# Fused attention and mixture of experts on one core: a new order of the attention's side work, its loads and its last fetches

### Which function is being tuned?

```python
x = x + attn(layernorm(x))            # x: 16 batches x 256 tokens x 128
x = x + moe(layernorm(x))
def attn(x):                          # 16 heads of 8
    q, k, v = split_heads(x @ Wq.T), split_heads(x @ Wk.T), split_heads(x @ Wv.T)
    q_c = q - q.mean(-1, keepdims=True); k_c = k - k.mean(-1, keepdims=True)
    cov = einsum('bhqd,bhkd->bhqk', q_c, k_c) / d
    q_var = (q_c * q_c).sum(-1, keepdims=True) / (d - 1)      # k_var likewise
    var = einsum('bhqo,bhko->bhqk', q_var, k_var) / d
    out = softmax(cov + var, -1) @ v
    return merge_heads(out) @ Wo.T
def moe(x):                           # 4096 tokens, 8 experts of width 512, top 2
    vals, idx = top_k(softmax(x @ Wg), 2); weights = vals / (vals.sum(-1) + 1e-9)
    routed = sum over the two experts of weights * (silu(x @ W1[e] + b1[e]) @ W2[e] + b2[e])
    return routed + 0.1 * (silu(x @ Ws1 + bs1) @ Ws2 + bs2)
```

### What does the change do?

The first tokens are loaded in three parts (batches 0 to 2, 3 to 7, 8 to 15), ahead of the constants, and VectorE takes the moments of the third part and all scales but the first part's at the head of iteration 0. W1 is loaded in four parts in iterations 0 to 3, no longer as a whole in iteration 0. Only the spare rows of dq and dk are filled. The rows of Q and K are written at the end of iteration b-2, the loads of the second half come first in an iteration. The maxima of each half of the heads are split, transposed and sent on their own; heads are transposed back and divided eight at a time in place of four; the two variance products go to two column groups of TensorE, on 64 partitions; the expert choice moves to iteration b+4; GpSimd copies the token numbers from constants; the final fetches have eight buffers in place of four. The phases' places on the engines move with this.

```diff
+        CHUNKS = (0, 6), (6, 16), (16, NT)
...
-            return b, (k // 2 if k % 2 else None), lag
+            b, lag = (i - 1, 1) if u >= 2 else (i - 2, 2)
+            return b, (u // 2 - 1) % G if u % 2 == 0 else None, lag
         def run(eng, iteration, before=None):
...
-        shared_at = [(B + 1, u) for u in range(2, UNITS)] + [(B + 2, u) for u in (0, 1, 2, 4, 5)]
+        shared_at = [(B + 1, u) for u in range(1, UNITS)] + [(B + 2, u) for u in (1, 3, 5)] + [(B + 3, u) for u in (0, 2, 3)]
...
+                def load_x(n):
+                    at = slice(CHUNKS[n][0] // QT, CHUNKS[n][1] // QT)
+                    sp.dma_start(xb[:, at, :], tokens[:, at, :]).then_inc(x_in[n], 16)
+                load_x(0)
+                sp.dma_start(cst[:, :], consts).then_inc(s["c_in"], 16)
                 for n, w in enumerate((Wq, Wk, Wv, Wo)):
                     sp.dma_start(wraw[:, n, :], w).then_inc(s["w_in"], 16)
-                sp.dma_start(xb[:, at[1], :], tokens[:, at[1], :]).then_inc(x_in[1], 16)
+                load_x(1)
+                sp.wait_ge(s["fill_r"], 1)
+                for i in range(2):
+                    sp.dma_start(dq[i][:, 3 * D + 3:, :], pads[:, 2:, :]).then_inc(s["fill_out"], 16)
+                    sp.dma_start(dk[i][:, 3 * D + 3:, :], pads[:, 0:SPARE, :]).then_inc(s["fill_out"], 16)
+                load_x(2)
...
-                sp.wait_ge(s["fill_r"], 3)
-                for i in range(2):
-                    sp.dma_start(dq[i].rearrange("(g j) r t -> (j r) g t", g=G), fill[:, 0, :, :]).then_inc(s["fill_out"], 16)
-                    sp.dma_start(dk[i].rearrange("(g j) r t -> (j r) g t", g=G), fill[:, 0, :, :]).then_inc(s["fill_out"], 16)
-                sp.wait_ge(s["fill_out"], 64)
-                for i in range(2):
-                    sp.dma_start(dk[i][:, 3 * D + 3:3 * D + 5, :], fill[0:2 * H, 1, 0, :]).then_inc(s["fill_out"], 16)
...
-                def load_w1():
-                    sp.dma_start(w1f[:, 0:NE, :], W1.rearrange("e h f -> h e f")).then_inc(s["w1_in"], 16)
-                    sp.dma_start(w1f[:, NE, :], Ws1).then_inc(s["w1_in"], 16)
+                sp.wait_ge(s["fill_out"], 16 * 5)
+                def load_w1(n):
+                    for e in range(2 * n, 2 * n + 2):
+                        sp.dma_start(w1f[:, e, :], W1[e]).then_inc(s_w1_in[n], 16)
+                    if n == NE // 2 - 1:
+                        sp.dma_start(w1f[:, NE, :], Ws1).then_inc(s_w1_in[n], 16)
...
                     nxt = 1 - par
+                    if has(i, 0):
+                        load(i, par, 1)
+                    if has(i, 1):
+                        maxima(i - 1, nxt, 1)
                     if has(i, -1):
                         b = i + 1
+                        sp.wait_ge(s["var_lo_r"], b + 1)
+                        for side, dram, hi, lo in ((0, dq, 0, 2), (1, dk, 1, 0)):
+                            rows, of = dram[nxt][:, 3 * D:3 * D + 3, :], slice(ROWS * side, ROWS * side + H)
+                            sp.dma_start(rows[:, hi:hi + 2, :], var_hi[of, :].unsqueeze(1).to_broadcast([H, 2, S])).then_inc(s["vars_out"], 16)
+                            sp.dma_start(rows[:, lo, :], var_lo[of, :]).then_inc(s["vars_out"], 16)
+                        wait_apart(sp, s["passed"], (s["rows_out"], ROWS_OUT * (b + 1)), (s["vars_out"], VARS_OUT * (b + 1)))
+                        load(b, nxt, 0)
+                    if has(i, 0):
+                        maxima(i, par, 0)
+                    if has(i, -2):
+                        b = i + 2
                         wait_apart(sp, s["passed"], *((s_ld[half], LOADS * (b - 1)) for half in range(2)))
                         sp.wait_ge(s["qk_lo_r"], b + 1)
                         for dram, part, at, again in ((dq, 0, 1, 0), (dk, 2, 0, 2)):
-                            rows = dram[nxt][:, 0:3 * D, :].rearrange("h (d n) t -> h d n t", n=3)
+                            rows = dram[par][:, 0:3 * D, :].rearrange("h (d n) t -> h d n t", n=3)
                             sp.dma_start(rows[:, :, at:at + 2, :].rearrange("h d n t -> h d (n t)"),
                                          qk_parts[:, part:part + 2, :].rearrange("p n t -> p (n t)")).then_inc(s["rows_out"], 16)
...
-                run(sp, iteration, {0: load_w1, 2: lambda: load_w2(0, 2), 3: lambda: load_w2(2, 4), 4: lambda: load_w2(4, 6), 5: lambda: load_w2(6, NE), B - 2: load_last_w2})
+                run(sp, iteration, {0: lambda: load_w1(0), 1: lambda: load_w1(1), 2: lambda: (load_w1(2), load_w2(0, 2)), 3: lambda: (load_w1(3), load_w2(2, 4)), 4: lambda: load_w2(4, 6), 5: lambda: load_w2(6, NE), B - 2: load_last_w2})
...
                 def clear():
                     for i in range(2):
-                        last = nc.gpsimd.memset(ka[i][:, :, :, :], 0.0)
-                    last.then_inc(s["ka_zero"], 1)
+                        nc.gpsimd.memset(ka[i][:, :, :, :], 0.0).then_inc(s["ka_zero"], 1)
...
@@ -407,6 +417,8 @@
                     c.done()
                     wait_apart(pool, s["passed"], (s["scat"], 16 * QT * TOPK * (b - 1)))
+                    n = QT * TOPK
+                    nc.gpsimd.tensor_copy(xrow[par][:, :, :, E:].bitcast(I32).rearrange("p q k o -> p (q k) o"), con("ids")[:, bass.ds(n * b, n)].unsqueeze(2))
...
-                    if has(i, -2):
-                        layer_norm_in(i + 2, par)
+                    if isinstance(i, int) and i == FIRST:
+                        layer_norm_in(0, par)
                     if has(i, 3):
                         rows_of_tokens(i - 3, nxt)
+                    if has(i, -3):
+                        layer_norm_in(i + 3, nxt)
...
+                        if u == 6 and has(i, -2):
                             b = i + 2
                             act.wait_ge(s["qk_ps"], b + 1)
                             wait(act, s["rows_out"], ROWS_OUT * b)
-                            src = mi["QK"].rearrange("p (a t) -> p a t", a=2)
-                            nc.scalar.activation(qk_hi, src, ACT.Copy).then_inc(s["qk_hi_r"], 1)
-                            wait(act, s["var_ps"], b)
-                            nc.scalar.activation(qk_sq[:, :, :], src, ACT.Square).then_inc(s["sq_r"], 1)
...
+                        if has(i, 1):
+                            b = i - 1
+                            g = u // 2
+                            for a in range(2):
+                                act.wait_ge(s["st_ps"], H * b + 2 * u + a + 1)
+                                if a == 0:
+                                    wait(act, s["pv_ps"], G * b + g - 1)
+                                nc.scalar.activation(probs[g % 2][:, 2 * (u % 2) + a, :, :].rearrange("p q t -> p (q t)"), ps_st[a], ACT.Exp).then_inc(s["exp_r"], 1)
+                        if u == 6 and has(i, -2):
+                            wait(act, s["var_ps"], i + 2)
+                            nc.scalar.activation(qk_sq[:, :, :], mi["QK"].rearrange("p (a t) -> p a t", a=2), ACT.Square).then_inc(s["sq_r"], 1)
+                        b, g, lag = pv_at(i, u)
+                        if g is not None and has(i, lag):
...
+                def heads_out(b, h):
+                    pe.wait_ge(s["ot_r"], G * b + GP * (h + 1))
+                    bank = misc(f"OTT{h}", "on_r", 2 * b + h + 1)
                     for q in range(QT):
-                        last = nc.tensor.transpose(bank[:, q * P:(q + 1) * P], oT[:, g, q * P:(q + 1) * P], con("ident"))
+                        for n in range(GP):
+                            at = slice((q * GP + n) * P, (q * GP + n + 1) * P)
+                            last = nc.tensor.transpose(bank[:, at], oT[:, GP * h + n, q * P:(q + 1) * P], con("ident"))
                     last.then_inc(s["ott_ps"], 1)
...
+                    pe.wait_ge(s["m_r"], 2 * b + half + 1)
+                    bank = misc(f"MT{half}", "mt_r", 2 * b + half + 1)
...
+                    if u == 5 and has(i, -2):
+                        b = i + 2
+                        pe.wait_ge(s["xnT_r"], b + 1)
+                        bank = misc("QK", "qk_lo_r", b + 1)
...
+                    if u == 7 and has(i, 1):
+                        heads_out(i - 1, 0)
+                def after_values(i, par, u):
                     if u == 0 and has(i, 1):
...
+                        maxima(i - 1, 1)
+                    if u == 2 and has(i, -1):
+                        b = i + 1
+                        pe.wait_ge(s["sq_r"], b + 1)
+                        bank = misc("VAR", "var_lo_r", b + 1)
+                        nc.tensor.matmul(bank[0:ROWS, 0:S], con("ind_q"), qk_sq[:, 0, :], start=True, stop=True, tile_position=(0, 0))
+                        nc.tensor.matmul(bank[ROWS:2 * ROWS, 0:S], con("ind_k"), qk_sq[:, 1, :], start=True, stop=True,
+                                         tile_position=(0, ROWS)).then_inc(s["var_ps"], 1)
+                    if u == 4 and has(i, 0):
+                        maxima(i, 0)
...
```

(165 more changed lines are left out.)

267 lines of the change are left out of this document (85 added, 182 removed).

### Where does the old version spend its time?

How to read it: one execution, slowest core, us unless ns; L and a number is a source line. 1 busy time by engine, 2 the same in 40 slices (tenths; PEclk the granted TensorE clock), 3 DMA queues, 4 the chain that set the end, 5 groups by cost and what they waited for, 6 DMA issues and landing times.

```text
span 583.2 us, 14658 instructions
## 1 busy us (share of the span) xinstructions
PE 494.9 (85%) x4178; PEld 349.9 (60%) x4178; DVE 388.0 (67%) x1257; ACT 321.6 (55%) x727; POOL 270.8 (46%) x526
## 2 busy tenths in 40 slices
PE   3667999999889999999899877998899999999900
PEld 2222455555555555555555444987699999999900
DVE  5558776787788778777877745457565655556346
ACT  1213777667766676767676667353345444454533
POOL 4445303445644563455435545253025666666620
PEclk9987999999999999999999999898899999999965
DMA  8272331342222212221232100002302222222157
GB/s 260 61 223 54 99 89 42 88 119 68 57 58 77 72 46 62 73 71 42 72 82 59 35 12 15 20 10 84 85 22 81 67 75 81 70 77 68 45 173 259
DMA packets 63100, 45.94 MB, mean 79 GB/s; under 512 B 8787, under 2 KB 58555, under 8 KB 63052
## 3 DMA queue, kind: packets, MB, share of 16 engines
q1 hardware_dynamic: 58508, 36.92, 22.5%
q0 software_dynamic: 4544, 8.44, 4.4%
HBM read 25.19 MB, written 20.78 MB: 79 GB/s over the span
## 4 chain that ended last, share of the span: by engine, by line
PE 41%; issue 22%; POOL 16%; DVE 9%; DMA 5%; SPq 3%; POOLq 2%; ACT 1%; DVEq 0%; ACTq 0%
PE ps L1090 15%; PE ps L1079 4%; PE ps L1080 4%; PE ps L1081 4%; PE ps L714 3%; POOL xrows L434 3%; DVE negmax L942 3%; PE ps L689 3%; PE ps L702 2%; POOL t L401 2%; POOL y L404 2%; POOL t L403 2%; POOL t L402 2%; DMA ka<-dk 1%; DMA xs<-L_attn_x 1%
## 5 line engine op out<-in xcount | busy, mean ns | idle before, releaser
L942 DVE TENSOR_REDUCE negmax<-ps 128x2 f32<-128x512 f32 x256 | 171.4, 680 | 69.8 <-PE ps L689 67.3
L499 ACT ACTIVATE probs<-ps 128x512 f32<-128x512 f32 x256 | 138.6, 595 | 46.4 <-PE ps L702 46.0
L689 PE MATMUL ps<-ka,qa 128*128 128x512 bf16 x256 | 89.0, 396 | 17.4 <-DVE negmax L942 9.9
L702 PE MATMUL ps<-qa,ka 128*128 128x256 bf16 x512 | 79.3, 274 | 6.6 <-DMA qa<-mT 6.0
L434 POOL DMA_INDIRECT xrows<-xrow,slot x64 | 63.7, 996 | 20.5 <-issue 20.5
L714 PE MATMUL ps<-probs,vx 128*32 128x256 f32 x1024 | 69.5, 385 | 0.0
L1310 POOL DMA_INDIRECT orows<-vx,probs x40 | 42.1, 1053 | 51.3 <-DVE vx L1248 41.2
L702 PEld LDWEIGHTS ps<-qa,ka 128*128 128x128 bf16 x512 | 45.2, 100 | 31.1 <-ACT probs L499 12.2
L401 POOL TENSOR_TENSOR t<-y 128x2 f32<-128x2 f32 x48 | 9.7, 202 | 111.4 <-DVE y L827 105.7
L689 PEld LDWEIGHTS ps<-ka,qa 128*128 128x128 bf16 x256 | 24.1, 98 | 55.0 <-DVE negmax L942 40.2
L1310 POOL DMA_INDIRECT orows<-vx,ka x38 | 39.8, 1046 | 21.4 <-DVE vx L1248 13.3
(11 more groups left out here) (206 smaller groups left out, 1130.7 us busy)
## 6 DMA issues: line engine op xcount, KB each, us to landing
qa<-dq SPq DMA_DIRECT2D x32, 128.0 KB, 2.1
ka<-dk SPq DMA_DIRECT2D x128, 32.0 KB, 1.9
probs<-xrows SPq DMA_DIRECT2D x20, 129.0 KB, 2.2
ka<-xrows SPq DMA_DIRECT2D x19, 129.0 KB, 2.2
dq<-qk_parts SPq DMA_DIRECT2D x16, 128.0 KB, 2.3
dk<-qk_parts SPq DMA_DIRECT2D x16, 128.0 KB, 2.4
w1f<-L_ffn_W SPq DMA_DIRECT2D x1, 2048.0 KB, 9.0
records<-L_ffn_W SPq DMA_DIRECT2D x8, 256.0 KB, 3.3
```

What stands on the lines that cost most here:

```text
L499: nc.scalar.activation(probs[g % 2][:, 2 * (k % 2) + a, :, :].rearrange("p q t -> p (q t)"), ps_st[a], ACT.Exp).then_inc(s["exp_r"], 1)
L689: nc.tensor.matmul(ps_s1[q][:, :, :], qa[par][:, g, q * P:(q + 1) * P], ka[par][:, g, j:j + 2, :], start=True, stop=True).then_inc(s["s1_p ...
L702: last = nc.tensor.matmul(ps_st[a][:, q * S:(q + 1) * S], ka[bp][:, g, j, q * P:(q + 1) * P], qa[bp][:, g, :], start=True, stop=True)
L942: nc.vector.tensor_reduce(negmax[:, q, 2 * u:2 * u + 2], ps_s1[q], AX.X, ALU.max, negate=True).then_inc(s["max_r"], 1)
```

### How fast was the old version?

| what | value |
| --- | --- |
| measured, median of 3 runs | 584.1 us (581.14 to 584.5) |
| the profiled execution | 585.09 us, span 583.2 us |
| TensorE busy (matmuls) | 494.9 us, 85% |
| VectorE, ScalarE, GpSimd busy | 388.0, 321.6, 270.8 us |
| TensorE busy in 60 to 120, 120 to 180, 180 to 240, 240 to 300 us | 55.80, 54.95, 55.43, 55.26 us of 60 each |
| TensorE busy in 0 to 15, 15 to 30, 30 to 45, 45 to 60 us | 4.75, 9.37, 10.03, 11.96 us of 15 each |
| the same in 560 to 583 us, and the DMA rate there | 0.00 us; 274 GB/s, DMA engines 79% busy |
| copies of the transposed maxima (mT, one in each iteration) | 16, first start 51.2 us, last 339.1 us |
| granted TensorE clock in 30 to 45 and 45 to 60 us | 0.89 and 0.77 of full speed; 1.00 from 60 to 360 us |

### Faster or slower?

Faster: a run takes 3.0% less time than it did.

The kernel after takes 566.0 us (565.61 to 567.49), the kernel before 584.3 us (581.14 to 587.01) beside it: a ratio of 0.970, 95% interval 0.966 to 0.974. The profiled executions have spans of 563.8 and 583.2 us.

A forecast was written before the change was run, and what follows sets the result against it. The prediction took TensorE to bound the kernel from 60 to 340 us, with start and end bound otherwise (the last 23 us by DMA alone). Its terms: 584 - 9 - 11 - 2 = 562 us, range 551 to 576.

The forecast's parts named there:

- The steady stretch: The attention iterations, bound by TensorE: fewer waits and overlapped variance products, less some new waits, save net 11 us.
- 9.5 us of waits: Steady stretch: TensorE's waits for the token rows (5.5 us) and for the maxima's DMA (4.0 us) should go.
- 7 us of TensorE work: Steady stretch: the two variance products, 15.6 us over some 15 iterations, overlap in two column groups and save about half.
- new waits: Steady stretch: low rows of Q and K wait behind ScalarE's square, transposed heads need their bank at once; no separate size.
- The way to the other side: VectorE, held behind the square, delays TensorE about 2 us in each of 16 iterations: 594 us; slower by over 1%, 0.04.
- The start: Before the steady stretch: fewer moments first, less W1 traffic and an earlier second half of keys save 9 us.
- The step with the 28 tiles of moments: Start: VectorE takes moments of 10 tiles, not 28, before the low rows of Q and K; 4.8 us less.
- The step with W1: Start: loading only a quarter of W1 then saves some 4 us of the 6.1 us landing of batch 0's second-half keys.
- The step with the order: Start: the second half of the keys is issued ahead of the next rows; no size of its own.
- The transition: Between attention and the experts: left even, no gain or loss.
- The end: Last 23 us, DMA alone: eight fetches under way instead of four save 2 us at most, as the bytes stay.

### Why was the prediction right in its time and wrong in several of its steps?

**What happened.** The kernel went from 584.3 to 566.0 us. The main cause is a shorter steady iteration of the attention: 19.69 us before and 18.83 after, which with the last iterations gives 10.8 us from iteration 4 on. Two parts of the change make it, and only together. The two variance products stand side by side in two column groups and take 0.61 us in place of 1.03. And the new order of the side work takes away two of TensorE's waits, for the maxima's way through DMA into qa and for the token rows from GpSimd. In nine steady periods, per iteration in us, with the idle time as the period less the busy time:

| kernel | period | TensorE busy | idle |
| --- | --- | --- | --- |
| before | 19.69 | 18.12 | 1.57 |
| before, with the variances overlapped | 19.77 | 17.71 | 2.06 |
| before, with the variances overlapped and both waits taken out | 19.21 | 17.74 | 1.47 |
| after, with the variances one after the other | 19.51 | 17.41 | 2.10 |
| after, with W1 loaded whole (this period is 18.83 in the kernel after, whose trace lacks records) | 18.82 | 16.98 | 1.84 |

The overlap takes 0.4 us of work out of either order. In the old order all of it comes back as idle time: the kernel took 584.4 us, beside 582.9 us for the kernel before, and those two waits grew from 5.4 to 11.2 us in eight iterations. In the new order it does not: with the variances alone put back the kernel took 573.8 us, 7.8 us more than after the whole change, the period 19.51. With the variances overlapped and both waits taken out of the kernel before it was 572.2 us, 12.2 us below the 584.4, with a period of 19.21; that kernel leaves out the subtraction of the row maxima. That taking the two waits away is what lets the overlap count is read from these rows together: no run took them out with the products one after the other. The new order by itself, the fourth row against the first, makes TensorE's busy time 0.7 us shorter and its idle time 0.5 us longer, a net 0.18 us. Where these 0.7 us come from no run shows: the ends of the records are modelled, and the places of many products changed at once. The Trainium skill, "TensorE: Matmul & The Clock Gate", Part 3 on packing small matmuls, says that matmuls at different column positions run concurrently in the array; by that section the trace agrees, with starts at 180.18 and 180.19 us.

**The steady stretch, predicted 11 us: right in size, wrong as a sum, and so by luck.** I added 9.5 us of waits to 7 us of TensorE work and took some back for new waits. The 7 us were well sized, 0.42 us in each of 16 iterations is 6.7 us (the rows' 15.6 us are of 13 iterations, not of 15). But the waits did not fall: the two named ones went, others came, and TensorE's idle time rose by 0.27 us an iteration, while its work fell by 1.13, of which the variances are 0.4. The 0.7 us of other work stood in no term. Nor are the terms independent. Where TensorE waits at the end of a chain that does not run through the products, work taken away ahead of the wait made the wait longer; measured alone the variances were worth nothing. In the new order they were worth 7.8 us, 0.68 us a period: 0.42 by TensorE, since the chain on which the slot matmuls wait runs through the products and the scores behind them, and 0.26 since VectorE's low rows, on the same chain, take 0.41 us on 64 partitions x 256 and 0.67 us on 16 x 512. The forecast had no term for that.

**The new waits: there, but elsewhere.** I expected VectorE to be held behind ScalarE's square, and the transposed heads behind VectorE. That wait is 0.6 us in all of 45 to 320 us. What came instead in that stretch are 8.0 us in front of the slot matmuls, which are the next to use the variances' PSUM bank, and 14 to 15 us for the row maxima (by two runs with the same steady stretch and all their records) where it was 7.8 before. I had not followed the order of the new bank assignment. The way to the other side, 2 us lost in each of 16 iterations on that square, did not come up; its sum was also off, as 594 us is the whole forecast of 562 plus 32, and with the start's gain alone, as written, it would have been 607.

**The start, predicted 9 us: 8.1 us by iteration 2, and the three steps given for it were wrong or half right; its cause stays open.** The step with the 28 tiles of moments failed: with 24 of the tiles back in front the time was 567.2 us, and the first row maxima started at 28.5 us against 28.3. The change only moves the other moments, 4.3 us and the scales behind them, in front of those maxima, so TensorE waits for the maxima where it would wait for keys. The step with W1 was half right: loaded whole, it makes TensorE wait 4.0 us for the first keys, but iteration 2 starts only 1.7 us later; in quarters it makes TensorE wait 4.8 us for keys two iterations on, and the time with W1 whole was 564.3 us, not told apart from 566.0. So that part of the change shows no gain. The step with the order, the keys' second half issued ahead of the next rows, does not hold for the first keys. For them both kernels have the same order: the four stores of the next rows and W1 go out ahead of it. In the timeline of the kernel before, first rows out, and second half:

```profile
20.13 0.56 SPq L344 DMA_DIRECT2D dq<-qk_parts  x1
32.25 0.60 SPq L328 DMA_DIRECT2D qa<-dq  x1
```

and in the kernel after, first rows out, next rows, W1, and second half:

```profile
15.13 0.65 SPq L369 DMA_DIRECT2D dq<-qk_parts  x1
23.32 0.54 SPq L369 DMA_DIRECT2D dq<-qk_parts  x1
25.83 1.09 SPq L314 DMA_DIRECT2D w1f<-L_ffn_W  x2
26.96 0.43 SPq L331 DMA_DIRECT2D qa<-dq  x1
```

The second half goes out 5.3 us earlier because the first rows go out 5.0 us earlier. Even that is not what the start's gain rests on: with the 24 tiles in front the second half went out at 30.25 us, 3.3 later, and iteration 2 came at 65.60 us against 66.39. That kernel is still 8.9 us ahead of the kernel before at iteration 2, and no run shows by what. One part may be TensorE's clock, for which the forecast had no term. The granted clock was 0.89 of full speed in 30 to 45 us and 0.77 in 45 to 60 in the kernel before, 0.84 and 0.93 after. These are means of its two levels, 2.4 and 1.2 GHz, so by an estimate from them the kernel before is at the lower one for some 10 us and the kernel after for 7. In the kernel before it fell behind a wait of 2.8 us for keys that ended at 40.7 us, and again in 45 to 50 us, where TensorE was busy for 2.58 of the 5 us.

**The transition, predicted even: right.** From the last row maxima to the first routed tile it is 81.7 us before and 81.3 after. A new wait of 5.0 us for the first token tile is in it; with two shared tiles moved behind the count it vanished, 3.0 us of a wait for VectorE's cast of that tile took its place, and the timed kernel at 562.6 us is not told apart from 566.0.

**The end, predicted 2 us: right.** The first fetch of expert rows to the end is 23.3 us before (583.2 - 559.9) and 21.3 after (563.8 - 542.5), by the rows of those fetches (two more go to ka, at 543.4 and 543.9 us):

```profile
L1072 SPq DMA_DIRECT2D records<-orows x4: 443/469/509, 544.3 to 545.9; - x4
L1072 SPq DMA_DIRECT2D probs<-orows x2: 344/385/426, 542.5 to 542.9; - x2
```

All eight are issued within 3.4 us now; before, the last went out at 571.8 us. The forecast's terms were 9, 11, 0 and 2; the marks of the two traces give 8.1 (start), less 1.7 lost by iteration 4, 7.7 and 3.1 (steady), 0.2 and 2.0, together 19.4 us of span, and 18.3 us in the medians. The sum came out since the errors in it, the waits above all, were made good by work that no term had.

### What carries over to other kernels?

Do not add a wait and the work ahead of it as two savings: ask which chain ends at the wait, and whether the work lies on it. When a part measures as worthless alone, look whether the waits behind it grew by what it saved; it may pay once the chain is shortened. And when work or traffic is moved out of a busy stretch, price the stretch that it lands in.

### What was not expected of the hardware?

Splitting the load of W1 did not make it free: with 0.5 MB parts in iterations 0 to 3, beside 0.5 MB of W2 in each of the iterations 2 to 5, TensorE waited 4.8 us for 128 KB of keys in two iterations (2.6 to 5.9 us in four traces with the same loads), and with W1 as one 2 MB load in iteration 0 it did not wait there at all. Loading it whole cost 1.7 us by iteration 2, less than the 6.1 us landing of the keys had suggested. And a shorter iteration came with more waiting: TensorE waited 14.6 us in eight iterations after the change and 11.3 before. Last, the column groups paid on another engine too: VectorE's subtraction of the variance rows took 0.41 us on 64 partitions x 256 and 0.67 us on 16 x 512, though the first is twice as many elements.
